# The gated product of a tile ahead of the low part of the next tile's rows, and two PSUM banks for the up projection

## The chip, the cores and the metric

One core of one Trainium2 chip runs the whole program. The metric is the device time of one execution in microseconds, from the first instruction to the last with what lies around them; less is better.

## The reference, cut to what matters

4096 tokens (16 sequences of 256) pass an embedding with a three-tap convolution, one attention layer, and a layer of 16 experts. Every token chooses up to four experts. The expert layer takes most of the time:

```python
h = _L0_tok_ref(x, L0_tok_conv_w)
h = h + _L0_attn_ref(_layernorm(h, axis=-1), W_qk, W_v, b_v)      # 16 x 256 tokens, width 128
...
for e in range(E):                                                # E = 16, hidden width 512
    h = jax.nn.silu(xf @ W1[e]) * (xf @ W3[e])
    out = out + tw[:, e:e + 1] * (h @ W2[e])
```

`xf` are the normalised rows, `tw` the routing weights, which are zero for all but up to four experts of a token.

## The kernel before

The tokens go through the front (embedding, attention, routing) in 8 chunks of 512. The routing of a chunk gives each of its rows up to four places in a buffer `sent` in HBM, which is ordered by expert; GpSimd sends the rows there (`send`, L424). Out of `sent` come 143 tiles of 128 rows, each of one expert, and each passes the expert layer by itself. There are seven stages: the tiles of stage c can be read once chunk c has been sent.

A tile t passes these steps:

- SyncE loads its 128 rows into `xs`, a ring of four (`load_rows`, L353), with the routing weights and the token's number behind the 128 values.
- TensorE transposes them (`transpose_xs`, L1102) into `xs_bank`; ScalarE copies that to `xsT` in a rounded form (the high part, `copy_xsT`, L581); VectorE subtracts the high part from the exact value and stores the low part (`low_of_xs`, L868).
- TensorE makes the gate projection (`gate`) and the up projection (`up`), each of three products with 512 columns, high by high, high by low and low by high (L1106, L1107, L1108 in `product`). Gate writes `gate_bank`, up writes `up_bank`; a PSUM bank holds one result.
- ScalarE takes the silu of gate into `hid` (L570). VectorE copies the row's target number (L876) and multiplies silu, routing weight and up (L879 in `hidden`): this is the gated product.
- TensorE transposes the result in four parts (`transpose_hid`, L1126), ScalarE copies it (L575), TensorE multiplies by W2 (`down`, L1133), ScalarE copies the result (L589), and GpSimd adds it to the sums in HBM by an indirect DMA (`add`, L438).

The work is written as one loop of steps, by hand and the same for each engine, and every engine works through its own list in order; semaphores with counts tie the lists. In step t, TensorE does gate and up of tile t+2, looks up the weights and transposes the rows of tile t+3, then (after a piece of the front, if there is one) down of tile t and the transposition of `hid` of tile t+1. ScalarE does the copy of `hid` of tile t, silu of t+2, the high part of t+3 and the copy of the result of t. VectorE does the low part of t+3, then the gated product of t+2, and then a piece of the front.

The front is cut into 16 pieces a chunk, one behind each tile step. Its routing on VectorE ends in `send_to` (L818), on which GpSimd's sends of that chunk wait. GpSimd has, beside the adds, 16 sends a chunk and, for the early chunks, four gathers of embedding rows (L415). The first tile is computed at about 146 us; from about 519 us on there is no front left, and the steps hold nothing but the tiles.

The waits that the change touches are these. Gate of tile t waits until the low part of t is there and silu of t-1 has read `gate_bank`. Up of tile t waits, through `hid_ready`, until the gated product of t-1 has read `up_bank`. The gated product waits for up and silu of its own tile. `xsT` and `hid` have two parts in turn, by the parity of the tile.

Of the kernel before, what the change touches and what calls it, by code (L numbers as in the profile page):

```python
# [5 lines left out]
F32 = mybir.dt.float32  # L6
# [7 lines left out]
P = 128  # L14
# [31 lines left out]
TILES = TOKENS * SLOTS // P + EXPERTS - 1  # L46
# [5 lines left out]
RING = 4  # L52
# [15 lines left out]
def tower_kernel(nc, ids, embedding, w_qk, w_v_t, b_v, w_route, w_gate, b_route, b_gate, w1, w3, w2, out):  # L68
    ctx = ExitStack()
    with ctx:  # L70
        def sb(name, shape, dt=F32):
            return ctx.enter_context(nc.sbuf_tensor(name, shape, dt))

        def sem(name):
            return ctx.enter_context(nc.semaphore(name))

        bank = [ctx.enter_context(nc.psum_tensor(f"bank{n}", [P, 512], F32)) for n in range(7)]
        gate_bank, up_bank, hid_bank, xs_bank, y_bank, front0, front1 = bank

        sent = nc.dram_tensor("sent", [SENT_ROWS, REC], F32, kind="Internal").ap()  # L80
        sums = [nc.dram_tensor(f"sums{n}", [TOKENS + P, D], F32, kind="Internal").ap() for n in range(2)]
# [114 lines left out]
        xs = sb("xs", [P, RING, REC])  # L196
        xsT = sb("xsT", [P, 2, 2, P], F32R)
        hid = sb("hid", [P, 2, HID])
# [57 lines left out]
        up_done = sem("up_done")  # L256
        gated_ready = sem("gated_ready")
        hid_ready = sem("hid_ready")
# [18 lines left out]
        def chunk(c):  # L277
            return c if 0 <= c < CHUNKS else None
# [4 lines left out]
        def entry(t):  # L283

            return t % (2 * STAGE) if stage_of(t) < STAGES else 2 * STAGE + t - (STAGES - 1) * STAGE
# [8 lines left out]
        def added_by(t):  # L294
            return 16 * (t // 2 + 1)

        def tile_at(k, s):


            t = (k - 1) * STEPS + s - LAG  # L300
            return t if -3 <= t < TILES else None
# [350 lines left out]
        def _(dve):  # L652
# [16 lines left out]
            tt, ts, stt = nc.vector.tensor_tensor, nc.vector.tensor_scalar, nc.vector.scalar_tensor_tensor  # L669
# [196 lines left out]
            def low_of_xs(t):  # L866
                dve.wait_ge(xsT_high, t + 1)
                tt(xsT[:, t % 2, 1, :], xs_bank[:, 0:P], xsT[:, t % 2, 0, :].bitcast(F32),  # L868
                   ALU.subtract).then_inc(xsT_low, 1)

            def hidden(t):
                column = dve.value_load(tile_column[0:1, entry(t):entry(t) + 1], min_val=D, max_val=D + EXPERTS - 1)
                dve.wait_ge(xs_in[t % RING], added_by(2 * (t // RING)))
                if t >= RING:
                    dve.wait_ge(added[t % 2], added_by(t - RING))
                nc.vector.tensor_copy(add_to[:, t % RING:t % RING + 1], xs[:, t % RING, REC - 1:])  # L876
                dve.wait_ge(up_done, t + 1)
                dve.wait_ge(gated_ready, t + 1)
                stt(hid[:, t % 2, :], hid[:, t % 2, :], xs[:, t % RING, bass.ds(column, 1)], up_bank[:, :],  # L879
                    ALU.mult, ALU.mult).then_inc(hid_ready, 1)  # L880

            def tile_step(t):
                if t is None:
                    return
                if t + 3 < TILES:
                    low_of_xs(t + 3)
                if 0 <= t + 2 < TILES:
                    hidden(t + 2)

            for k in range(FIRST, LAST + 1):  # L890
                a, n, r = chunk(k + 3), chunk(k + 2), chunk(k + 1)
                which = slice(0 if a is not None else 1, 2 if n is not None else 1)
                for s in range(STEPS):
                    tile_step(tile_at(k, s))
                    if s == 1 and r is not None:
                        softmaxes(r)
# [52 lines left out]
            for t in steps_after():  # L949
                tile_step(t)  # L950
# [7 lines left out]
        def _(pe):  # L958
# [145 lines left out]
            def product(to, t, which):  # L1104
                high, low = (w[which][:, bass.ds(weights_at[t], HID)] for w in (w_high, w_low))
                mm(to[:, :], xsT[:, t % 2, 0, :], high, start=True, stop=False)  # L1106
                mm(to[:, :], xsT[:, t % 2, 0, :], low, start=False, stop=False)  # L1107
                return mm(to[:, :], xsT[:, t % 2, 1, :], high, start=False, stop=True)  # L1108
# [7 lines left out]
                product(gate_bank, t, 0).then_inc(gate_done, 1)  # L1116

            def up(t):
                pe.wait_ge(hid_ready, t)
                product(up_bank, t, 1).then_inc(up_done, 1)  # L1120

            def transpose_hid(t):
                pe.wait_ge(hid_ready, t + 1)
# [13 lines left out]
            def tile_begin(t):  # L1137
                if t is None:
                    return
                if 0 <= t + 2 < TILES:  # L1140
                    gate(t + 2)
                    up(t + 2)
                if t + 3 < TILES:
                    find_weights(t + 3)
                    transpose_xs(t + 3)
# [9 lines left out]
            for k in range(FIRST, LAST + 1):  # L1155
                a, n, r = chunk(k + 3), chunk(k + 2), chunk(k + 1)
                for s in range(STEPS):
                    t = tile_at(k, s)
# [62 lines left out]
```

## Time and profile before

| | us |
|---|---|
| median of 3 runs | 723.76 (722.17 to 724.7) |
| the profiled execution's own time | 721.28 |
| its span, first to last instruction | 719.6 |
| TensorE busy | 582.6 (81%) |
| VectorE busy | 348.6 (48%) |
| ScalarE busy | 357.4 (50%) |
| GpSimd busy | 387.8 (54%) |

The busy times are shares of the span. A matmul's end in the trace is modelled, so the distances from start to start tell more than the durations, and the text below reads these. An idle time that is put down to "issue" is one for which the profile saw no releaser in front of that very instruction; the wait may stand on a register instruction just ahead of it.

### The profile page before, as it was taken

To read this page: it belongs to the slowest core of one execution; us is meant where nothing else is said; L and a number is where in the kernel's file an instruction comes from. 1 tells how busy PE (TensorE), PEld (TensorE's weight loads), DVE (VectorE), ACT (ScalarE), POOL (GpSimd) and SP (SyncE) were. 2 spreads that over 40 slices of the span, in tenths; PEclk is the share of its full clock that TensorE was granted. 3 is DMA by queue.
4 is the path that set the end of the run, shared out by engine and by line. 5 is a ranking of instruction groups with operands and counts; after the bars stand their busy time and mean duration, and the time that the engine had idled before them with its cause. 6 is when DMAs were issued, how large, how long until landed. Compare 5 with 4: busy or idle time off the path is not lost.

```text
span 719.6 us, 14134 instructions
## 1 busy us (share of the span) xinstructions
PE 582.6 (81%) x3373; PEld 450.4 (63%) x3373; DVE 348.6 (48%) x1242; ACT 357.4 (50%) x819; POOL 387.8 (54%) x328
## 2 busy tenths in 40 slices
PE   3753554579899989998998998998699999999950
PEld 2542343458677876877786676676577777777740
DVE  1378546464566547455746644542533333333313
ACT  2465443165657566555656655443355455455520
POOL 7200744617766775777467577665744445444440
PEclk9788676889999999999999999999999999999985
DMA  6980431224433433343333333344332332332339
GB/s 199 404 267 15 176 112 60 64 53 80 75 71 50 80 70 66 62 96 50 67 57 61 68 62 64 54 74 93 68 42 40 45 44 40 45 43 41 40 45 327
DMA packets 65259, 62.45 MB, mean 87 GB/s; under 512 B 9120, under 2 KB 54432, under 8 KB 65184
## 3 DMA queue, kind: packets, MB, share of 16 engines
q0 software_dynamic: 26736, 25.19, 21.6%
q1 hardware_dynamic: 37296, 34.27, 16.2%
q10 hardware_dynamic: 1152, 2.10, 0.8%
q8 instruction: 35, 0.57, 0.3%
q14 instruction: 40, 0.33, 0.2%
HBM read 33.92 MB, written 27.60 MB: 85 GB/s over the span
## 4 chain that ended last, share of the span: by engine, by line
PE 40%; POOL 17%; issue 16%; DVE 10%; DMA 9%; SPq 4%; ACT 4%; DVEq 1%; POOLq 0%; ACTq 0%
PE bank L1133 11%; POOL sent L424 9%; PE bank L1106 7%; POOL sums L438 5%; PE bank L1107 5%; PE bank L1108 5%; PE bank L1126 4%; PE bank L1102 3%; DMA sums<-y,add_to 3%; POOL taps L415 2%; DMA taps<-embedding,ids_sb 2%; DVE hid L879 2%; DMA xs<-sent 1%; DMA sent<-rows,send_to 1%; DMA w_raw<-sums 1%
## 5 line engine op out<-in xcount | busy, mean ns | idle before, releaser
L438 POOL DMA_INDIRECT sums<-y,add_to x143 | 224.8, 1572 | 175.7 <-ACT y L589 112.9
L424 POOL DMA_INDIRECT sent<-rows,send_to x128 | 126.1, 985 | 120.7 <-DVE send_to L818 83.8
L1133 PE MATMUL bank<-w_sb,hidT 128*128 x1144 | 160.2, 284 | 1.9 <-ACT hidT L575 1.7
L1106 PE MATMUL bank<-w_high,xsT 128*128 x286 | 135.1, 472 | 18.3 <-DVE xsT L868 8.6
L1133 PEld LDWEIGHTS bank<-w_sb,hidT 128*128 128x128 f32 x1144 | 140.8, 193 | 10.3 <-issue 3.0
L868 DVE TENSOR_TENSOR xsT<-bank,xsT 128x128 fp32r<-128x128 f32 x143 | 41.7, 292 | 196.9 <-ACT xsT L581 195.4
L1108 PE MATMUL bank<-w_high,xsT 128*128 x286 | 114.2, 399 | 0.0
L1107 PE MATMUL bank<-w_low,xsT 128*128 x286 | 114.2, 399 | 0.0
L879 DVE SCALAR_TENSOR_TENSOR hid<-hid,xs,bank 128x512 f32<-128x512 f32 x143 | 106.9, 747 | 12.9 <-issue 3.8
L589 ACT COPY y<-bank 128x128 f32<-128x128 f32 x143 | 37.9, 265 | 117.3 <-PE bank L1133 117.2
L570 ACT ACTIVATE hid<-bank 128x512 f32<-128x512 f32 x143 | 85.6, 599 | 20.7 <-PE bank L1108 6.4
L575 ACT COPY hidT<-bank 128x512 f32<-128x512 f32 x143 | 83.9, 587 | 22.9 <-PE bank L1126 22.6
L1106 PEld LDWEIGHTS bank<-w_high,xsT 128*128 128x128 f32 x286 | 54.6, 191 | 63.7 <-issue 62.1
L1126 PE MATMUL bank<-wide,hid 128*128 128x128 f32 x572 | 86.3, 274 | 0.0
L581 ACT CAST xsT<-bank 128x128 fp32r<-128x128 f32 x143 | 38.0, 266 | 88.2 <-PE bank L1102 88.2
L1126 PEld LDWEIGHTS bank<-wide,hid 128*128 128x128 f32 x572 | 67.8, 143 | 0.0
L1108 PEld LDWEIGHTS bank<-w_high,xsT 128*128 128x128 f32 x286 | 54.5, 191 | 12.8
L1102 PEld LDWEIGHTS bank<-wide,xs 128*128 128x128 f32 x143 | 20.2, 141 | 58.6 <-issue 40.6
L1107 PEld LDWEIGHTS bank<-w_low,xsT 128*128 128x128 f32 x286 | 55.0, 192 | 1.4
L1102 PE MATMUL bank<-wide,xs 128*128 128x128 f32 x143 | 43.0, 301 | 14.2 <-DMA xs<-sent 12.0
L876 DVE CAST add_to<-xs 128x1 int32<-128x1 f32 x143 | 22.0, 154 | 64.7 <-issue 62.2
L415 POOL DMA_INDIRECT taps<-embedding,ids_sb x32 | 31.4, 982 | 12.1 <-issue 8.8
(165 smaller groups left out, 601.5 us busy)
## 6 DMA issues: line engine op xcount, KB each, us to landing
xs<-sent SPq DMA_DIRECT2D x143, 72.5 KB
w_raw<-w SPq DMA_DIRECT2D x16, 512.0 KB, 9.7
w_sb<-w SPq DMA_DIRECT2D x8, 512.0 KB, 11.8
w_raw<-sums SPq DMA_DIRECT2D x16, 256.0 KB, 6.2
sums<-y,add_to POOLq DMA_INDIRECT x143
sums<-y SPq DMA_DIRECT2D x1, 2048.0 KB, 18.6
sums<-h SPq DMA_DIRECT2D x8, 256.0 KB, 2.4
sent<-rows,send_to POOLq DMA_INDIRECT x128, 2.4
```

The costliest lines, as they stand in the source:

```text
L415: nc.gpsimd.indirect_dma_start(out=taps_at[c][:, t, :], out_offset=None, in_=embedding[:, :], in_offset=bass.IndirectOffsetOnAxis(ap=ids_s ...
L424: nc.gpsimd.indirect_dma_start(out=sent[:, :], out_offset=bass.IndirectOffsetOnAxis(ap=send_to_of[:, c % 2, s, t:t + 1], axis=0), in_=rows ...
L438: nc.gpsimd.indirect_dma_start(out=sums[t % 2][:, :], out_offset=bass.IndirectOffsetOnAxis(ap=add_to[:, t % RING:t % RING + 1], axis=0), i ...
L570: nc.scalar.activation(hid[:, t % 2, :], gate_bank[:, :], ACT.Silu).then_inc(gated_ready, 1)
L575: nc.scalar.copy(hidT[:, :], hid_bank[:, :]).then_inc(hidT_ready, 1)
L879: stt(hid[:, t % 2, :], hid[:, t % 2, :], xs[:, t % RING, bass.ds(column, 1)], up_bank[:, :], ALU.mult, ALU.mult).then_inc(hid_ready, 1)
L1102: nc.tensor.transpose(xs_bank[:, 0:P], xs[:, t % RING, 0:D], ident).then_inc(xs_transposed, 1)
L1106: mm(to[:, :], xsT[:, t % 2, 0, :], high, start=True, stop=False)
L1107: mm(to[:, :], xsT[:, t % 2, 0, :], low, start=False, stop=False)
L1108: return mm(to[:, :], xsT[:, t % 2, 1, :], high, start=False, stop=True)
L1126: last = nc.tensor.transpose(hid_bank[:, m * P:(m + 1) * P], hid[:, t % 2, m * P:(m + 1) * P], ident)
L1133: last = mm(y_bank[:, 0:D], hidT[:, m * P:(m + 1) * P], w2_sb[:, bass.ds(weights_at[t] + m * D, D)], start=(m == 0), stop=(m == HK - 1))
```

## The change

VectorE's step has its two parts exchanged: the gated product of tile t+2 comes first, then the low part of tile t+3. Up writes two PSUM banks in turn, by the parity of the tile, so that up of tile t waits for the gated product of t-2 and no longer for that of t-1. The eighth bank of PSUM is used for it. No instruction is added or taken away.

```diff
-        bank = [ctx.enter_context(nc.psum_tensor(f"bank{n}", [P, 512], F32)) for n in range(7)]
-        gate_bank, up_bank, hid_bank, xs_bank, y_bank, front0, front1 = bank
+        bank = [ctx.enter_context(nc.psum_tensor(f"bank{n}", [P, 512], F32)) for n in range(8)]
+        gate_bank, up_bank0, up_bank1, hid_bank, xs_bank, y_bank, front0, front1 = bank
+        up_banks = up_bank0, up_bank1
...
-                stt(hid[:, t % 2, :], hid[:, t % 2, :], xs[:, t % RING, bass.ds(column, 1)], up_bank[:, :],
+                stt(hid[:, t % 2, :], hid[:, t % 2, :], xs[:, t % RING, bass.ds(column, 1)], up_banks[t % 2][:, :],
                     ALU.mult, ALU.mult).then_inc(hid_ready, 1)
...
             def tile_step(t):
                 if t is None:
                     return
+                if 0 <= t + 2 < TILES:
+                    hidden(t + 2)
                 if t + 3 < TILES:
                     low_of_xs(t + 3)
-                if 0 <= t + 2 < TILES:
-                    hidden(t + 2)
...
             def up(t):
-                pe.wait_ge(hid_ready, t)
-                product(up_bank, t, 1).then_inc(up_done, 1)
+                if t >= 2:
+                    pe.wait_ge(hid_ready, t - 1)
+                product(up_banks[t % 2], t, 1).then_inc(up_done, 1)
```

On VectorE, two tile steps without front work between them stand like this before (TENSOR_LOAD and ISA read the column of the routing weight into a register; the last two rows of a step are the wait and the gated product):

```order
L868 TENSOR_TENSOR xsT<-bank,xsT 128x128 [waits xsT_high]
L872 TENSOR_LOAD tile_column
L872 ISA x2
L876 CAST add_to<-xs 128x1 [waits added1,xs_in1]
L879 ISA [waits gated_ready,up_done]
L879 SCALAR_TENSOR_TENSOR hid<-hid,xs,bank 128x512
L868 TENSOR_TENSOR xsT<-bank,xsT 128x128 [waits xsT_high]
L872 TENSOR_LOAD tile_column
```

In the changed kernel the same place on VectorE reads as follows, where each line number is one higher:

```order
L873 TENSOR_LOAD tile_column
L873 ISA x2
L877 CAST add_to<-xs 128x1 [waits added1,xs_in1]
L880 ISA [waits gated_ready,up_done]
L880 SCALAR_TENSOR_TENSOR hid<-hid,xs,bank 128x512
L869 TENSOR_TENSOR xsT<-bank,xsT 128x128 [waits xsT_high]
L873 TENSOR_LOAD tile_column
```

The low part, which stood ahead of the register load, now stands right behind the gated product.

On TensorE, the start of a tile step before is this: gate into bank0, up into bank1, the look-up of the next tile's weights, and the transposition of the next rows into bank3.

```order
L1106 ISA [waits gated_ready,xsT_low]
L1106 MATMUL bank0<-w1_high_49,xsT 128x512
L1107 REGISTER_ALU
L1107 MATMUL bank0<-w1_low_51,xsT 128x512
L1108 MATMUL bank0<-w1_high_49,xsT 128x512
L1106 REGISTER_ALU [waits hid_ready]
L1106 MATMUL bank1<-w3_high_50,xsT 128x512
L1107 REGISTER_ALU
L1107 MATMUL bank1<-w3_low_52,xsT 128x512
L1108 MATMUL bank1<-w3_high_50,xsT 128x512
L1097 TENSOR_LOAD tile_weights
L1102 MATMUL bank3<-wide,xs 128x128 [waits xsT_low,xs_in0]
```

In the changed kernel the same step on TensorE writes up into bank2, and the step behind it into bank1 again; its wait has the same name and a count that is one lower:

```order
L1107 REGISTER_ALU [waits hid_ready]
L1107 MATMUL bank2<-w3_high_50,xsT 128x512
L1108 REGISTER_ALU
L1108 MATMUL bank2<-w3_low_52,xsT 128x512
L1109 MATMUL bank2<-w3_high_50,xsT 128x512
L1098 TENSOR_LOAD tile_weights
```

TensorE's list is otherwise the same: nothing moved on it but the bank and the count.

## Rows read from the trace of the kernel before

**Rows 1.** Busy time by engine in the stretch without front work

```profile
core 0: us, PE busy (x) PEld busy (x) DVE busy (x) ACT busy (x) POOL busy (x), PEclk, DMA share, GB/s
519.00:689.00 170.00, 167.93 (x952) 122.72 (x953) 60.34 (x152) 85.72 (x200) 78.63 (x51) 1.00 0.31 42
```

**Rows 2.** Waits of the whole span: us, times, longest

```profile
PEld bank L1106 <- issue: 62.1, 122, 3.8
```

**Rows 3.** Timeline of one step without front work: start us, us, engine, line

```profile
603.06 0.48 PE L1106 MATMUL bank<-w_high,xsT 128*128 x1
603.09 0.75 DVE L879 SCALAR_TENSOR_TENSOR hid<-hid,xs,bank 128x512 f32<-128x512 f32 x1
...
603.93 0.19 PEld L1106 LDWEIGHTS bank<-w_high,xsT 128*128 128x128 f32 x1 [0.37 <-issue]
603.97 0.47 PE L1106 MATMUL bank<-w_high,xsT 128*128 x1
...
604.50 0.40 PE L1108 MATMUL bank<-w_high,xsT 128*128 x1
...
604.85 0.30 PE L1102 MATMUL bank<-wide,xs 128*128 128x128 f32 x1
...
605.19 0.27 ACT L581 CAST xsT<-bank 128x128 fp32r<-128x128 f32 x1 [0.56 <-PE bank L1102]
605.49 0.29 DVE L868 TENSOR_TENSOR xsT<-bank,xsT 128x128 fp32r<-128x128 f32 x1 [1.65 <-ACT xsT L581]
...
606.39 0.48 PE L1106 MATMUL bank<-w_high,xsT 128*128 x1
606.42 0.75 DVE L879 SCALAR_TENSOR_TENSOR hid<-hid,xs,bank 128x512 f32<-128x512 f32 x1
```

**Rows 4.** Timeline of a step whose gated product was early, at 332 us

```profile
331.67 0.75 DVE L879 SCALAR_TENSOR_TENSOR hid<-hid,xs,bank 128x512 f32<-128x512 f32 x1
...
332.40 0.48 PE L1106 MATMUL bank<-w_high,xsT 128*128 x1
...
333.19 0.40 PE L1106 MATMUL bank<-w_high,xsT 128*128 x1
...
333.89 0.27 PE L1102 MATMUL bank<-wide,xs 128*128 128x128 f32 x1
...
335.25 0.48 PE L1106 MATMUL bank<-w_high,xsT 128*128 x1
```

**Rows 5.** Timeline, three pairs: an instruction and what follows its end

```profile
689.04 0.40 PE L1108 MATMUL bank<-w_high,xsT 128*128 x1
689.59 0.75 DVE L879 SCALAR_TENSOR_TENSOR hid<-hid,xs,bank 128x512 f32<-128x512 f32 x1 [1.08 <-PE bank L1108]
...
353.92 0.17 DVE L818 CAST send_to<-place_in 128x16 int32<-128x16 f32 x1
354.01 0.28 DVE L868 TENSOR_TENSOR xsT<-bank,xsT 128x128 fp32r<-128x128 f32 x1
...
153.75 0.29 DVE L868 TENSOR_TENSOR xsT<-bank,xsT 128x128 fp32r<-128x128 f32 x1
...
154.18 0.49 PE L1106 MATMUL bank<-w_high,xsT 128*128 x1 [0.31 <-DVE xsT L868]
```

**Rows 6.** Timeline, first and last of 51 ups from 519 us on

```profile
519.69 0.47 PE L1106 MATMUL bank<-w_high,xsT 128*128 x1 [2.07 <-DVE hid L879]
...
688.50 0.47 PE L1106 MATMUL bank<-w_high,xsT 128*128 x1
```

**Rows 7.** The chain that ended last, two of its pieces: start us, us

```profile
288.24 0.19 DVE send_to L818
...
317.32 3.15 DMA taps<-embedding,ids_sb
```

**Rows 8.** Waits of GpSimd from 354 to 382 us

```profile
POOL sums L438 <- ACT y L589: 5.1, 6, 1.6
```

**Rows 9.** Waits of TensorE's weight loads from 404 to 461 us

```profile
PEld bank L1106 <- issue: 8.2, 14, 1.8
```

**Rows 10.** Timeline of VectorE at 518 us

```profile
518.60 0.15 DVE L876 CAST add_to<-xs 128x1 int32<-128x1 f32 x1 [2.49 <-DMA sums<-y,add_to]
```

## The prediction

> **What bounds the kernel now.** I read the busy time by stretch first. From 519 to 689 us, a quarter of the program with 50 tile steps and no front, TensorE is busy for 167.93 of 170.00 us at the full granted clock, VectorE for 60.34, ScalarE for 85.72 and GpSimd for 78.63 [rows 1]. That looks like a TensorE that can't be helped, but matmul records overlap, so I went on to the starts. The waits of the whole span hold 62.1 us in 122 pieces in which the first weight load of a product group sat idle with no releaser named [rows 2]. The timeline of one step names it. The gated product runs from 603.09 to 603.84, and the first weight load of up follows at 603.93, 0.09 us later, after 0.37 us of idleness [rows 3]. I went through all 143 tiles in the same view: in 117 of them that load starts 0.09 to 0.14 us after a gated product ends. So up waits for the product of the tile before, which must first have read `up_bank`.
>
> Why is the product that late? It stands behind the low part in VectorE's list. The transposition of the next rows starts at 604.85, ScalarE copies it at 605.19, the low part runs from 605.49 to 605.78, and then come the register load, the copy of the target and, at 606.42, the product [rows 3], although its up was finished shortly after 604.90. The ring is up, transposition, ScalarE's copy, low part, product, next up. It takes a whole step: gate starts at 603.06 and 606.39, which is 3.33 us.
>
> A step whose product was early shows what TensorE takes by itself. At 332 us the product ended at 332.42, long before its up. Gate starts at 332.40, up 0.79 later (0.91 in the waiting step), the transposition 0.70 after that (0.88), the next gate 1.36 after that (1.54): together 2.85 us [rows 3, 4]. A late up costs three times: by the wait itself, by 0.18 us at the transposition, whose weight look-up TensorE's sequencer can no longer do ahead, and by 0.18 us behind that. 3.33 less 2.85 is 0.48 us a step.
>
> Before 519 us other things take turns at the end of the chain. Once a chunk it runs from `send_to` (288.24) through GpSimd's sends, adds and gathers to the landing of the embedding rows, whose transfer begins at 317.32 and takes 3.15 us [rows 7]. In such a stretch a quicker tile step only makes TensorE wait longer for the gather.
>
> **The change part by part.** No instruction is added, so all costs are of order and waits.
>
> *The second bank.* Up of t now waits for the product of t-2, which by either order ends over two steps before. This wait is gone for all tiles; what hid the product's 0.75 us on VectorE is TensorE's own work on the transposition and on down.
>
> *The new order.* What is late next is the low part, for which the next gate waits. I count from the start of up's third matmul. The last tile has a product that waited for nothing but its up: the matmul starts at 689.04, the product at 689.59, 0.55 later [rows 5]; it ends at 0.55 + 0.75 = 1.30. Where the low part had its input ready and stood behind another instruction, it started 0.08 us before that one's end (353.92 + 0.17 = 354.09 against 354.01) and took 0.28 [rows 5]. Its input is ready at 0.35 + 0.34 + 0.27 = 0.96 at the latest [rows 3], so it runs from 1.22 to 1.51. A gate that waited for its low part started 0.14 us after it (153.75 + 0.29 = 154.04 against 154.18) [rows 5]: 1.65. From gate to up are 0.79 us [rows 4] and from up to its third matmul 0.53 (603.97 to 604.50) [rows 3], less 0.07 because the second matmul of a group that wasn't held up starts closer: 1.65 + 0.79 + 0.46 = 2.90 us. TensorE's own 2.85 lies just below. I take 2.90, VectorE's new ring, against 3.33; bounds are 2.85 and, if TensorE's sequencer doesn't get its lead back, 2.85 + 0.18 + 0.18 = 3.21.
>
> *The stretch without front.* 51 ups begin at 519.69 to 688.50 [rows 6]: 50 steps of 3.376 us, of which 3.335 is the common one and the rest a few irregular ones that I leave in. Gain: 50 x (3.335 - 2.90) = 21.8 us (bounds 50 x 0.485 = 24.3 and 50 x 0.125 = 6.3).
>
> *The start of that stretch.* At 518.60 VectorE gets an add's completion for which it waited 2.49 us [rows 10]. Then the low part was done and gate too, and up started 1.09 us later (519.69) [rows 6]. Now low part and gate are queued behind: 518.60 + 0.21 + 0.75 - 0.08 + 0.29 + 0.14 = 519.91 for gate and 0.79 more for up, 520.70. Loss: 1.0 us, once.
>
> *The stretches with front.* VectorE's piece of the front starts when both parts of its tile step are done. Before, that was 607.17 - 604.50 = 2.67 us after up's third matmul [rows 3]; now 1.51. So `send_to` can be up to 1.1 us earlier. It is released once a chunk, and in four chunks something that can't be hurried hangs on it in the chain, as at 288.24 [rows 7]: 4 x 1.1 = 4.4 us. From 354 to 382 us the chain goes through TensorE, but GpSimd is close behind: it waited 5.1 us for results in six pieces [rows 8]. A third of that I count as pauses that it makes anyhow, and half of the remaining 3.4 us as room to be gained; I take 1.1 + 1.6 = 2.7. From 404 to 461 us up waited in 14 tiles, 8.2 us in all [rows 9]; at 0.25 us a tile, half of the 0.48 because VectorE's table work and ScalarE's table loads also hold steps there, 3.5 us. Together 10.6 (bounds: 3, if front and GpSimd swallow most of it, and 14).
>
> Sum: 21.8 - 1.0 + 10.6 = 31.4 us off the profiled execution's 721.28, so 689.9. The median of the runs lies 2.5 above that execution; I keep that distance and round for the unknown half of each bound: **693 us**.
>
> The rules of the Trainium skill speak against both halves. The product holds the engine no longer than it runs: the next instruction started 0.08 us before the end of the one ahead [rows 5]. The Trainium skill, page "VectorE: DVE Perf Modes", section "The DRAIN you can't avoid", says that behind each VectorE instruction the pipe drains for about its duration less 266 ns, and nothing starts until then. For a product of 748 ns this would be an estimated 0.48 us; it is a rival below if the drain came on top of the duration, and by the rows it lies within it. On the bank: the same skill, page "TensorE: Matmul & The Clock Gate", section "HAM oscillation — how this bites in real kernels", reports a kernel in which double buffering of PSUM gave no further gain (126.6 to 125.5 us). That kernel waited for DMAs; here the 117 loads of up right behind a product say that the bank is what is waited for.
>
> **The rivals.**
>
> *The sequencer's lead stays lost* (0.17): a wait now stands at gate in place of that at up. If TensorE's sequencer can't do the look-up ahead in the 1.49 us between gate and transposition, the step is 3.21, the stretch gives 6.3, the front 4: 721.3 - 9.3 + 2.5 = 714; half-lost, at 3.05, 703. For it: 0.05 us of slack is so little that gate will wait in most tiles. Against: after a late up, 0.88 us sufficed from its first matmul to the transposition (603.97 to 604.85) [rows 3], and the new wait is 0.79 earlier.
>
> *More than forecast* (0.13): TensorE's own 2.85 us rules, the irregular steps vanish, the front gives 14: 721.3 - 24.3 - 2 + 1 - 14 + 2.5 = 684. Against it: the gathers at 317 us, which hide the early steps.
>
> *Up isn't held by the bank* (0.05), so the change does nothing there: the 0.37 us belongs to the register instruction ahead of up. Then 3.33 stays and the front gives a little: 722. Against it: steps as in rows 4, with the same register instruction and no gap.
>
> *Slower* (0.05): the low part is held behind the product until its pipe is empty, and gate, which was never late, now is. With a hold of h after the product's end the step is 2.98 + h; from h = 0.36 on it is longer than before. At 0.48 it is 3.46, that is 50 x 0.125 = 6.3 us more, and 1.5 at the start of the stretch, with nothing from the front: 721.3 + 7.8 + 2.5 = 732. Against it: 353.92 to 354.01.
>
> **How the numbers follow.** The likeliest case (0.60), VectorE's ring of 2.88 to 3.00 us, gives 688 to 700, and 693 is in its middle. 685 to 711 takes in that case, most of the first rival and part of the second, and leaves out about 2 in 10. A measurement of this kernel tells about 0.3% from no change, 2.2 us. Faster: 0.60 + 0.17 + 0.13 and a little of the third, 0.91; same: 0.04; slower: 0.05.
>
> **What would show it.** Right: from 519 us on gates start 2.88 to 3.0 us apart; up's first load loses its 0.37 us and sits 0.6 us behind gate's; the product starts 0.55 us after up's third matmul and the low part just before its end; TensorE's idle time, if any, stands before gate, with the low part as its releaser. `send_to` is 1 us earlier within its chunk, and the gather at the chunk's start is waited for longer. Wrong: steps of 3.2 with the gap before the transposition still there (the sequencer); a gap between product and low part (the hold); or adds of GpSimd that start on a DMA's completion every time, a bound that I hold to be far, since its 78.63 busy us in 170 are under half.

## The result, and the profile after

The changed kernel takes 703.09 us (700.5 to 705.72, 4 runs) against 723.92 us before: a ratio of 0.972, interval 0.967 to 0.976. In a second comparison, beside the experiments, it was 701.08 against 722.08, ratio 0.970 (0.968 to 0.973). The forecast was 693, range 685 to 711: faster, inside the range, by 21 us and not by 31. The profiled execution took 700.5 us, the fastest of the four; its span is 698.8 against 719.6, and the sum below is made between these two. Ratios and intervals, here and below, leave out a run that is more than 1.5% above the fastest run of the same kernel, which touches two runs of one experiment (the wait filled with products).

Busy time in the stretch without front work, and the waits there (us in total, times, longest), of the changed kernel:

```profile
core 0: us, PE busy (x) PEld busy (x) DVE busy (x) ACT busy (x) POOL busy (x), PEclk, DMA share, GB/s
519.00:669.00 150.00, 146.72 (x956) 128.34 (x955) 55.01 (x151) 85.75 (x200) 77.58 (x50) 1.00 0.34 46
...
DVE add_to L877 <- DMA sums<-y,add_to: 49.7, 43, 2.9
DVE hid L880 <- PE bank L1109: 45.8, 45, 2.4
PEld bank L1107 <- issue: 4.6, 6, 1.2
PE bank L1107 <- DVE xsT L869: 3.3, 5, 1.0
```

The same 50 steps are 20 us shorter than in [rows 1]. The 62.1 us of [rows 2] are 36.9 in 33 pieces over the whole span, and in this stretch 4.6 in 6. One step of it, by start and length:

```profile
604.83 0.49 PE L1107 MATMUL bank<-w_high,xsT 128*128 x1
...
605.62 0.40 PE L1107 MATMUL bank<-w_high,xsT 128*128 x1
...
606.09 0.40 PE L1109 MATMUL bank<-w_high,xsT 128*128 x1
...
606.32 0.27 PE L1103 MATMUL bank<-wide,xs 128*128 128x128 f32 x1
...
606.63 0.75 DVE L880 SCALAR_TENSOR_TENSOR hid<-hid,xs,bank 128x512 f32<-128x512 f32 x1 [1.37 <-PE bank L1109]
...
607.30 0.28 DVE L869 TENSOR_TENSOR xsT<-bank,xsT 128x128 fp32r<-128x128 f32 x1
...
607.72 0.50 PE L1107 MATMUL bank<-w_high,xsT 128*128 x1
```

Up stands 0.79 us behind gate, the product starts 0.54 us after up's third matmul, the low part 0.67 us after the product, the next gate 0.42 after that: 2.89 us a step. In [rows 3] it was 3.33.

I followed the copy of y of all 143 tiles. Between tile 90 and tile 139 the changed kernel gains 19.3 us, and before tile 90 it gains only 1.2: it was 4.5 us ahead at tile 88 and lost 3.3 of them over the two tiles at the start of the stretch. The forecast had 21.8, 10.6 and a loss of 1.0. Three things had to be explained: the missing gain in the front stretches, the start of the stretch, and six late steps. From gate to gate the four longest of these take 3.68, 3.76, 3.97 and 4.09 us, and the six together lie 4.5 us above 2.89.

### The profile page after: what moved, and what is told of

It is laid out like the page before. It is cut to its first block, busy times and chain, and to the rows that moved or that the text cites. A ratio compares the mean times of both kernels' runs of the same rounds, so it can differ in the third digit from the quotient of the medians.

```text
span 698.8 us, 14116 instructions
## 1 busy us (share of the span) xinstructions
PE 547.8 (78%) x3373; PEld 468.6 (67%) x3373; DVE 336.6 (48%) x1242; ACT 356.8 (51%) x819; POOL 387.6 (55%) x328
## 4 chain that ended last, share of the span: by engine, by line
PE 28%; POOL 24%; issue 19%; DMA 12%; DVE 9%; ACT 4%; SPq 3%; DVEq 1%; POOLq 0%; ACTq 0%
POOL sent L425 13%; POOL sums L439 8%; PE bank L1135 8%; DMA sums<-y,add_to 5%; PE bank L1107 4%; PE bank L1109 4%; PE bank L1108 4%; PE bank L1128 3%; POOL taps L416 3%; DMA sent<-rows,send_to 2%; DMA xs<-sent 2%; DMA taps<-embedding,ids_sb 1%; DMA w_raw<-sums 1%; DVE w_low L864 1%; PE bank L1103 1%
## 5 line engine op out<-in xcount | busy, mean ns | idle before, releaser
L1135 PE MATMUL bank<-w_sb,hidT 128*128 x1144 | 153.6, 278 | 1.7 <-ACT hidT L576 1.7
L1107 PE MATMUL bank<-w_high,xsT 128*128 x286 | 130.0, 455 | 29.1 <-DVE xsT L869 29.1
L1109 PE MATMUL bank<-w_high,xsT 128*128 x286 | 116.1, 406 | 0.0
L1108 PE MATMUL bank<-w_low,xsT 128*128 x286 | 115.8, 405 | 0.0
L1107 PEld LDWEIGHTS bank<-w_high,xsT 128*128 128x128 f32 x286 | 55.5, 194 | 45.6 <-issue 36.9
L1109 PEld LDWEIGHTS bank<-w_high,xsT 128*128 128x128 f32 x286 | 55.6, 194 | 13.4
L1103 PE MATMUL bank<-wide,xs 128*128 128x128 f32 x143 | 40.2, 281 | 16.2 <-DMA xs<-sent 16.2
L979 PE MATMUL bank<-taps,wide 128*128 128x256 f32 x32 | 13.3, 506 | 32.2 <-DMA taps<-embedding,ids_sb 21.4
```

The lines of the kernel that those rows point to most:

```text
L1103: nc.tensor.transpose(xs_bank[:, 0:P], xs[:, t % RING, 0:D], ident).then_inc(xs_transposed, 1)
L1135: last = mm(y_bank[:, 0:D], hidT[:, m * P:(m + 1) * P], w2_sb[:, bass.ds(weights_at[t] + m * D, D)], start=(m == 0), stop=(m == HK - 1))
```

## The experiments

All times are medians. Each group of kernels was compared with the kernel before on one chip, each ratio has its 95% interval, and distances inside a kernel are read from one profiled execution of it.

### Which half of the change does it

The first comparison has the two banks alone, the new order alone, both with the new order only from tile 93 on, and the changed kernel again. The first kernel keeps the banks and puts the order back:

```
             def tile_step(t):
+                if t + 3 < TILES:
+                    low_of_xs(t + 3)
                 if 0 <= t + 2 < TILES:
                     hidden(t + 2)
-                if t + 3 < TILES:
-                    low_of_xs(t + 3)
```

> Two banks for up, VectorE's old order (low part, then product). Theory A, that up's wait is all there was to gain and the new order only puts low part and gate behind the product: without it nothing holds TensorE in the stretch without front, gates stand 2.85 us apart (TensorE's own), and the losses of the changed kernel at the start of that stretch and at the steps with ScalarE's table load are gone: 694 us (690 to 698). Theory B, that the product must come first to be early enough and the bank alone only moves the wait: gates 3.2 to 3.33 us apart, 715 to 724.

Measured: 692.48 us against 722.08, ratio 0.957 (0.954 to 0.960). It is the fastest of the four and beats the changed kernel by 8.6 us. Its span is 690.9. In the stretch without front gates stand 2.83 to 2.85 us apart, and no step is late. Gate and up of two neighbouring steps of this kernel:

```profile
599.43 0.48 PE L1107 MATMUL bank<-w_high,xsT 128*128 x1
600.21 0.40 PE L1107 MATMUL bank<-w_high,xsT 128*128 x1
602.26 0.48 PE L1107 MATMUL bank<-w_high,xsT 128*128 x1
603.06 0.39 PE L1107 MATMUL bank<-w_high,xsT 128*128 x1
```

That is TensorE's own step, 2.85 us in [rows 4]. The second bank alone takes the product off the ring. The new order then puts the low part behind it and brings VectorE's ring of 2.89 back.

The second kernel has the new order with one bank, as in the change but without its lines on banks and counts.

> The new order, one bank for up. Theory A: the product ends 1.30 us after up's third matmul, and the gate behind it starts at 1.65, so the wait of up on one bank is always met: same time and the same 2.89 us between gates as the changed kernel, 703 us (within 2). Theory B, that both halves are needed: up still waits, 3.2 us or more between gates, 715 or more.

Measured: 701.74 us, ratio 0.971 (0.969 to 0.972), the same as the changed kernel. With the product early enough, one bank is free in time: from 519 to 669 us the first weight load of a product group sat idle in 6 places only. So the two halves are two cures for one wait. Either alone removes it, the bank brings 29.6 us and the order 20.3, and together they bring what the weaker one does.

The third kernel has two banks and takes the new order from tile 93 on:

```
+PRODUCT_FIRST_FROM = 93
...
+                product_first = t + 2 >= PRODUCT_FIRST_FROM
+                if product_first and t + 2 < TILES:
+                    hidden(t + 2)
                 if t + 3 < TILES:
                     low_of_xs(t + 3)
-                if 0 <= t + 2 < TILES:
+                if 0 <= t + 2 < TILES and not product_first:
                     hidden(t + 2)
```

> Two banks; product first only from tile 93 on, the old order before it. Theory A: up to 518 us as e1, then 2.89 us between gates as in the changed kernel: 2 us above e1, 696 us. Theory C, that the changed kernel's losses before 519 us don't come from the order but from the rest (clock, transfers): 703.

> The changed kernel once more, beside the others on one chip, since its four runs spread from 700.5 to 705.7: 700 to 706, gates 2.89 us apart from 521 us on.

Measured: 699.71 us, ratio 0.969 (0.967 to 0.972), and 701.08 for the changed kernel. At tile 90 the third is 5.1 us ahead of the kernel before, and the banks alone, the same program up to there, 2.6. Two profiled executions of the same code thus lie 2.5 us apart there, which is more than lies between the banks alone and the changed kernel (1.2), so theory C isn't decided. The late steps of 3.3 to 4.1 us are there again from tile 93 on, which is why it missed its number, 696, by 4 us. They belong to the new order, whatever ran before.

### The late steps

VectorE at the late step of 600 us in the changed kernel, GpSimd's scatter-adds around it, and a usual step for comparison:

```profile
595.42 1.55 POOL L439 DMA_INDIRECT sums<-y,add_to  x1 [1.34 <-ACT y L590]
...
600.65 0.15 DVE L877 CAST add_to<-xs 128x1 int32<-128x1 f32 x1 [2.81 <-DMA sums<-y,add_to]
600.86 0.75 DVE L880 SCALAR_TENSOR_TENSOR hid<-hid,xs,bank 128x512 f32<-128x512 f32 x1
601.52 0.28 DVE L869 TENSOR_TENSOR xsT<-bank,xsT 128x128 fp32r<-128x128 f32 x1
601.94 0.50 PE L1107 MATMUL bank<-w_high,xsT 128*128 x1 [0.88 <-DVE xsT L869]
...
605.18 1.55 POOL L439 DMA_INDIRECT sums<-y,add_to  x1 [2.34 <-ACT y L590]
...
608.57 0.15 DVE L877 CAST add_to<-xs 128x1 int32<-128x1 f32 x1 [0.99 <-DMA sums<-y,add_to]
```

The cast ahead of the product may overwrite `add_to` only when the scatter-add of four tiles before has landed. Usually that is 3.39 us after its start (605.18 to 608.57), and the product, which waits for up anyhow, doesn't feel it. Here it was 5.23 us (595.42 to 600.65). Product, low part and gate, queued behind the cast, all came late. In the old order the low part goes first, and this cast runs later: from 525 us on the kernel with the banks alone has no such wait at all.

Three of the four longest late steps are such landings (5.01, 5.22 and 5.33 us behind the start). The fourth, of 3.68 us, goes through the same cast, but there the landing took the usual 3.44 us and the scatter-add itself had started late, 1.76 us after the copy of its y ended, where the one before it started after 0.28, and for that the profile names no releaser:

```profile
540.12 1.55 POOL L439 DMA_INDIRECT sums<-y,add_to  x1 [2.83 <-issue]
...
543.56 0.15 DVE L877 CAST add_to<-xs 128x1 int32<-128x1 f32 x1 [2.53 <-DMA sums<-y,add_to]
```

The next kernel moves the cast behind the low part:

```
-                if t >= RING:
-                    dve.wait_ge(added[t % 2], added_by(t - RING))
-                nc.vector.tensor_copy(add_to[:, t % RING:t % RING + 1], xs[:, t % RING, REC - 1:])
...
+            def put_place(t):
+                if t >= RING:
+                    dve.wait_ge(added[t % 2], added_by(t - RING))
+                nc.vector.tensor_copy(add_to[:, t % RING:t % RING + 1], xs[:, t % RING, REC - 1:]).then_inc(placed, 1)
...
                     low_of_xs(t + 3)
+                if 0 <= t + 2 < TILES:
+                    put_place(t + 2)
```

> The changed kernel, but the cast that puts the tile's row numbers into add_to (line 877), and its wait for the scatter-add of four tiles before, stand behind the low part instead of ahead of the product; SyncE's load of rows and GpSimd's scatter-add wait for it by a semaphore of its own. Theory C (the late steps of the new order, 3.7 to 4.1 us where the others take 2.89, are late landings of the scatter-add, waited for ahead of the product, and through the product by the low part and the next gate): in the stretch without front work no step over 3.1 us, which gives 4.4 us back, and some more in the front stretches, where 47 casts waited 60 us in all: 694 us (690 to 698). Theory D (the late steps come from elsewhere, say from TensorE or the instruction stream): the same few late steps of 3.7 to 4.1 us, 701 us.

Measured: 700.24 us, ratio 0.968 (0.964 to 0.971), no change from the changed kernel. In the trace theory C holds for the steps: from tile 93 to tile 139 none is over 2.96 us. But nearly all are 2.94 or 2.95 now:

```profile
603.26 0.40 PE L1116 MATMUL bank<-w_high,xsT 128*128 x1
...
603.86 0.75 DVE L880 SCALAR_TENSOR_TENSOR hid<-hid,xs,bank 128x512 f32<-128x512 f32 x1 [1.93 <-PE bank L1116]
```

The product starts 0.60 us after up's third matmul, not 0.54. That no cast stands right ahead of it any more may be why; it wasn't tested. It makes 2.5 us over 46 steps, against 4.5 won back. In the front stretches the kernel lost: at tile 88 it is 1.1 us behind the kernel before, where the changed kernel is 4.5 ahead, and the start of the stretch, below, brings the two level again. That the late steps come through the cast's wait ahead of the product is shown. Why a landing or a scatter-add is late at times isn't, and my number for the whole, 694, was wrong: the time is the one that theory D gave.

### Where the front stretches' gain goes

The banks alone, although faster in every plain step, are 0.5 us ahead of the kernel before at tile 7 and 3.2 us behind it at tile 8. There TensorE waits for the gather of the embedding rows. In the kernel with two banks alone, TensorE's embedding products at 190 us, and the windows around them:

```profile
190.00 1.22 PE L979 MATMUL bank<-taps,wide 128*128 128x256 f32 x2 [2.92 <-DMA taps<-embedding,ids_sb]
...
core 0: us, PE busy (x) PEld busy (x) DVE busy (x) ACT busy (x) POOL busy (x), PEclk, DMA share, GB/s
184.00:187.00 3.00, 3.00 (x17) 2.46 (x15) 2.49 (x12) 2.64 (x5) 2.09 (x4) 1.00 0.45 70
187.00:190.00 3.00, 0.08 (x1) 0.00 (x1) 2.25 (x12) 1.98 (x9) 2.50 (x2) 0.85 0.45 133
190.00:196.00 6.00, 6.00 (x23) 5.46 (x23) 0.63 (x1) 0.27 (x1) 1.95 (x2) 0.50 0.24 48
```

TensorE was idle for 2.92 us, and behind that the granted clock was 0.50, the lower level of 1.2 GHz, for six microseconds. The kernel before waited 1.31 us at this place and ran on at full clock. Three kernels take this up. The first has two banks and the old order and moves the second group of embedding products one step later, the second, also with two banks and the old order, keeps TensorE busy during the wait, and the third moves the group in the kernel before.

```
-                    if s == 0 and a is not None:
-                        for b in range(BC):
-                            embed(a, b)
+                    if s == 0 and a is not None:
+                        embed(a, 0)
                     if s == 1 and n is not None:
                         transpose_probs(n, 0)
+                    if s == 1 and a is not None:
+                        embed(a, 1)
```

> Two banks with the old order (692.5 us), and the second group of embedding products of each chunk stands one step later in TensorE's order, behind the next tile's gate and up. Theory E (what the two banks gained in the front stretches is lost where TensorE waits for the gather at a chunk's start, 2.9 to 3.3 us three times, and by the clock of 1.2 GHz behind the first two of these waits, 2.6 and 1.6 us): the step of tiles 8, 24 and 40 falls from 12.1, 11.2 and 9.9 us to about 7 to 8 us, and the whole to 684 us (681 to 688). Rival F (the front's own chain holds these steps, the wait only shows it): the steps shrink by under 1 us, 691 to 693 us.

The second adds, ahead of that wait:

```
+                if b == 1 and c >= 3:
+                    for _ in range(11):
+                        mm(to[:, 0:SEQ], ident, wide[:, 0:SEQ], start=True, stop=True)
```

> Two banks with the old order, and ahead of the wait for the gather TensorE makes 11 products of 128x256 whose result is overwritten, about 2.4 us of work; nothing else is moved. It tells the clock from the wait. Theory E: the wait's end stays where the gather lands, and behind it the clock stays at its upper level, so 2.6 us at tile 8 and 1.6 us at tile 24 come back: 688 us. Rival G (the lower clock behind the wait costs nothing that lasts): 692 us. A third outcome, if the extra products hold the gate up: over 694 us.

> The kernel before with only the second group of embedding products moved one step later. Its waits for the gather are 1.3, 1.6 and 1.6 us and the clock did not fall behind them. Theory E: these 4.4 us come back: 718 us (716 to 720). Rival F: 722 us, no change.

Measured: the first 694.27 us, ratio 0.961 (0.958 to 0.964); the second 697.44 us, with six runs from 690.28 to 700.94, ratio 0.960 (0.956 to 0.965); the third 722.82 us, ratio 1.000 (0.998 to 1.002). None is faster than its parent. In the first the step of tile 8 fell from 12.10 to 5.46 us, better than asked, and five steps on everything was lost again. TensorE's first transposition of the next stage's rows, in this kernel:

```profile
205.88 0.96 POOL L425 DMA_INDIRECT sent<-rows,send_to  x1 [0.30 <-issue]
207.14 1.61 POOL L439 DMA_INDIRECT sums<-y,add_to  x1 [0.31 <-issue]
209.06 1.58 POOL L439 DMA_INDIRECT sums<-y,add_to  x1 [0.30 <-issue]
209.70 2.54 SPq L354 DMA_DIRECT2D xs<-sent  x3
211.60 0.48 PE L1103 MATMUL bank<-wide,xs 128*128 128x128 f32 x1 [3.33 <-DMA xs<-sent]
```

The wait had moved there, and the low clock with it: the granted clock is 1.00 from 190 to 196 us and 0.50 from 211.6 to 215.

In the second, the 11 products are 22 matmuls in the trace and took 4.91 us, twice what I had reckoned and 2 us more than the wait that they were to fill, so its time can't tell the theories apart. Its profile, of a run of 700.73 us, tells of the clock alone. They did hold the clock: the embedding products behind them took 0.59 us a pair, not 1.22. Then the wait of 3.14 us came at the same transposition, at 213.39, and the clock fell there, to 0.50 from 213 to 216. The theory of the gather and the clock describes where the time is seen, not what sets it. That is rival F, a chain of the front's own.

The xs rows above name it. Those rows can be loaded only when the chunk's last send has landed, and in the kernel with the later embedding products GpSimd issues almost without a pause from `send_to` to that send. Its waits between 226 and 277 us there:

```profile
POOL sent L425 <- issue: 4.6, 15, 0.3
POOL sums L439 <- issue: 3.7, 12, 0.4
POOL taps L416 <- issue: 1.2, 4, 0.3
POOL sums L439 <- ACT y L590: 0.8, 1, 0.8
POOL sent L425 <- DVE send_to L819: 0.5, 1, 0.5
```

All but 1.3 us are the 0.3 us between two issues. From `send_to` to the chunk's last send stand 11 additions of 1.6 us, 16 sends of 1.0 and 4 gathers of 1.0, each with 0.3 ahead: some 47 us of each chunk of about 65.5 us. The piece measures 47.4 us in this kernel. It isn't without pauses in the others: in the kernel before (222.6 to 272.1 us) it holds 3.5 us of waits for y, in four additions, and 0.7 for a landing besides, and in the changed kernel (224.5 to 274.8 us) 4.6 us of waits for y, in five. The chain that ended last points there too: 24% of the changed kernel's lies on GpSimd, 17% of the kernel's before.

To test it, the gathers leave GpSimd. These kernels leave the look-up out, and the first 512 rows of the table stand in for the tokens' own:

```
-                    if s in (12, 15) and k >= -1 and chunk(k + 4) is not None:
-                        gather(k + 4, (12, 15).index(s))
...
+            def take_rows(c, b):
+                sp.wait_ge(scores_done, nth(0 if c == RINGED else c - 1, b))
+                for t in range(2 * b, 2 * b + 2):
+                    sp.dma_start(taps_at[c][:, t, :], embedding[t * P:(t + 1) * P, :]).then_inc(gathered_late[b], 16)
```

> Leaves out the look-up of the embedding rows for the chunks from the fourth on: SyncE copies the first 512 rows of the table into taps by plain transfers at the same places of the program, so that GpSimd issues four indirect transfers less for each chunk (its rows: 1.0 us each and 0.3 between them, 5.2 us a chunk). All else is the kernel with two banks and the old order (692.5 us). Theory H (between the `send_to` of one chunk and the last row sent for it GpSimd issues without a pause, some 47 us of each 65.7 us, and the load of the next stage's first rows waits for that: GpSimd's queue sets the chunk's period, and what the tile steps gain in front work becomes a wait for the gather or for xs): each of the four or five chunks becomes some 4 to 5 us shorter, 672 us (665 to 680). Rival I (GpSimd's queue only shows the pace of the tile steps, which TensorE or VectorE set): only the waits for the gather go, 3 us a chunk at most and given back at the tile five steps on, as the kernel with the later embedding products showed: 690 us (687 to 693).

> The same part left out, on the kernel before. There GpSimd did wait about 1 us for y at four of its additions in the same 49 us, so the tile steps bound with it. Theory H: about 2 us a chunk, 714 us (709 to 718), clearly less than it brings with two banks. Rival I: 722 us or, if the wait for the gather (1.5 us a chunk) comes back whole, 716 us, and then the gain with two banks is no larger than here.

> The same part left out, on the changed kernel. Theory H: the steps that the new order shortened in the front stretches show once GpSimd has room, some 4 us a chunk: 684 us (678 to 690), but not as far as with the old order and two banks, since the low part stands behind the product and the cast behind a landing. Rival I: 698 us (695 to 701).

| kernel | as it is | without the look-ups | gain | tile 0 to 56, gain |
|---|---|---|---|---|
| before | 722.97 | 716.75, ratio 0.989 (0.985 to 0.994) | 6.2 | 5.2 |
| changed | 701.08 | 687.19, ratio 0.953 (0.948 to 0.958) | 13.9 | 8.8 |
| two banks alone | 692.48 | 676.61, ratio 0.935 (0.931 to 0.940) | 15.9 | 12.2 |

The last column is the time between the copies of y of tiles 0 and 56, three chunks with look-ups, in the profiled executions. The same 5.2 us of GpSimd's work a chunk is worth 1.7 us a chunk before, 2.9 in the changed kernel and 4.1 with two banks. The distances from one `send_to` to the next say the same: over the three chunks from 157 us on they shrink by 1.7, 3.0 and 4.1 us a chunk (means: 65.5 to 63.9, 65.9 to 62.9, 66.2 to 62.1). Rival I asked for 690 us with two banks and for no more gain there than on the kernel before. So GpSimd's queue is a bound of each chunk, and the more so the quicker the tile steps are. It isn't the only one, since of the 5.2 us at most 4.1 come back, and in the changed kernel only 3. Two things went at once here, the issues and the landing for which TensorE waited, and these kernels don't tell them apart. My numbers were 3 to 5 us too low, the order right. (The last two kernels as they are come from the first comparison, whose kernel before took 722.08 us, within 1 us of this one.)

The last kernel is a whole one, the later embedding products with GpSimd's order changed in the fourth step of each chunk:

```
-                    if t is not None and t >= 1:
+                    if t is not None and t >= 1 and s != 3:
                         add(t - 1)
                     if s < 4 and chunk(k) is not None:
                         for n in range(2):
                             send(k, 8 + 2 * s + n)
+                    if t is not None and t >= 1 and s == 3:
+                        add(t - 1)
```

> A whole kernel: two banks, old order, the later embedding products (694.3 us), and in the fourth step of each chunk GpSimd issues its last two sends ahead of that step's scatter-add instead of behind it. The last send of each chunk then stands 1.9 us earlier in the queue (an addition takes 1.6 us and 0.3 before it). Theory H: the first rows of the next stage are loaded 1.9 us earlier, four times, and every chunk is 1.5 to 1.9 us shorter: 687 us (684 to 690). Rival I, or a wait for the later addition that eats it: 694 us (692 to 696).

Measured: 691.41 us, ratio 0.955 (0.950 to 0.959). Its parent had 0.961 (0.958 to 0.964). The wait of TensorE for the next stage's first rows shrank at three of the four places. Two of them:

```profile
211.24 0.33 PE L1105 MATMUL bank<-wide,xs 128*128 128x128 f32 x1 [0.61 <-DMA xs<-sent]
...
274.35 0.33 PE L1105 MATMUL bank<-wide,xs 128*128 128x128 f32 x1 [1.06 <-DMA xs<-sent]
```

They were 3.33 and 2.85 us in the parent. The third fell from 3.33 to 0.64, and the fourth stayed (1.43 and 1.51). The whole gained 2.9 us by the medians and 4.3 by the ratios, whose intervals overlap, where 7 were expected. It can't be told from the banks alone with their 0.957. The trace shows where the rest went. From one `send_to` to the next the parent takes 66.4, 64.9 and 65.5 us and this kernel 62.8, 64.7 and 64.9. In the last two of these the piece up to the last send is 1.8 us shorter, as meant, and the piece from there to the next `send_to` 1.2 to 1.6 longer. So an earlier last send alone isn't enough. What holds the second piece stays open.

## Why the prediction was right, and where it was wrong

**Up is held by the product of the tile before: right.** Either half of the change takes the 0.37 us of [rows 3] away, and the forecast of 693 us missed by 10 because of the terms further down.

**TensorE's own step of 2.85: right.** It is the step of the kernel with the banks alone. What I hadn't drawn from it is that the second bank reaches it without the new order. I costed the two edits as one, and the better kernel was one half alone.

**VectorE's ring of 2.90: right, 2.89.** The terms 0.55 and 0.14 from [rows 5] measured 0.54 and 0.14, and the low part starts 0.08 us before the product's end, as from `send_to` there. The rows from which the 0.08 was taken had an instruction of 0.17 us ahead, not one of 0.75, so it was luck in part that it held. The rival of the drain that comes on top is out. The Trainium skill, page "VectorE: DVE Perf Modes", section "The DRAIN you can't avoid", would put an estimated 0.48 us of drain behind this product; the same section says, which the prediction left out, that an instruction that isn't held starts earlier. By these rows the low part started 0.67 us after the start of a product that ran 0.75. What the Trainium skill reports of double buffering of PSUM in one kernel (page "TensorE: Matmul & The Clock Gate", section "HAM oscillation — how this bites in real kernels", 126.6 to 125.5 us) doesn't carry over: here the second bank alone gave 4.3%.

**The sequencer's lead: kept.** From gate to the transposition are 1.49 us (604.83 to 606.32), which the rival doubted.

**The stretch without front, 21.8 forecast, 19.3 measured.** The size was off by what I had "left in", the irregular steps. They grew from 2 to 4.5 us, because the wait for a scatter-add's landing, which stood behind the low part, now stands ahead of it. I listed what the product is queued in front of, and not what it is itself queued behind.

**The start of that stretch: this term was too small, 1.0 forecast, 3.3 measured over tiles 89 and 90.** There the changed kernel has:

```profile
515.31 0.15 DVE L877 CAST add_to<-xs 128x1 int32<-128x1 f32 x1 [6.34 <-DMA sums<-y,add_to]
...
516.62 0.79 PE L1107 MATMUL bank<-w_high,xsT 128*128 x1 [2.61 <-DVE xsT L869]
...
518.06 0.63 PE L1107 MATMUL bank<-w_high,xsT 128*128 x1
```

The mechanism is the forecast one: a landing, then product, low part and gate in line behind it. But gate waited 4.92 and 2.61 us in two neighbouring steps, and the clock fell. From gate to up is 1.44 us instead of 0.79, in each of the two. With the banks alone this place shows a gain of 1.9 us. That the clock makes 1.3 of the missing 2.3 us is read from these rows and wasn't tested apart. The first of the two waits of gate is in every kernel (3.54 us before, 4.21 with the banks alone, 4.67 with the cast last). The second is in none of these three, and it is the cast's: counted from the end of the last send, y of tile 90 comes after 9.2 us in the changed kernel, 7.1 before, and 4.6 both with the banks alone and with the cast last. So the loss belongs to the cast ahead of the product, and not to the low part behind it.

**The front stretches: this step failed, 10.6 forecast, 4.5 measured at tile 88 and nothing up to tile 56.** The text said that `send_to` can be up to 1.1 us earlier, four times, and that the room of [rows 8] would give 1.6 more. The first half of that came true: from a chunk's last send to the next `send_to` are 16.2 us where they were 17.1. `send_to` and the last send of that chunk, before and in the changed kernel:

```profile
222.61 0.17 DVE L818 CAST send_to<-place_in 128x16 int32<-128x16 f32 x1
...
271.10 0.95 POOL L424 DMA_INDIRECT sent<-rows,send_to  x1 [0.30 <-issue]
```

```profile
224.53 0.17 DVE L819 CAST send_to<-place_in 128x16 int32<-128x16 f32 x1
...
273.80 0.96 POOL L425 DMA_INDIRECT sent<-rows,send_to  x1 [0.31 <-issue]
```

This piece was 48.5 us and is 49.3 now, and with it the gain is gone. In [rows 7] the next `send_to` was at 288.24, and now it is at 289.97; from 157 to 354 us three chunks took 196.6 us before and take 197.8 now. I had named this queue of sends, adds and gathers, and took it for something that only moves with its start. It holds 47 us of GpSimd's own issues, so that no more than its few pauses can be won there, and these didn't shrink: 4.2 us before, 4.6 now. Why they didn't, while the steps of tiles 16 to 23 took 25.4 us instead of 26.0, stays open. I had also read GpSimd's 78.63 busy us of 170 in the stretch without front [rows 1] and called a bound by its adds far; that says nothing of the front stretches. The gather's landing, too, hangs on this queue. From 404 to 461 us, where no gathers are left in the queue, the 3.5 us of [rows 9] came as forecast: the copy of y gained 3.65 us from tile 59 to 76.

In the front stretches the new order has small prices of its own as well. At the steps in which ScalarE loads a table, the product waits for silu, and now the next gate with it:

```profile
352.48 0.75 DVE L880 SCALAR_TENSOR_TENSOR hid<-hid,xs,bank 128x512 f32<-128x512 f32 x1 [0.45 <-ACT hid L571]
...
353.56 0.49 PE L1107 MATMUL bank<-w_high,xsT 128*128 x1 [0.77 <-DVE xsT L869]
```

What they cost in all stays open.

## What to carry to other kernels

When a change cures one wait in two ways, cost each alone: the cheaper one may be the better, and the other may bring its own queue along. Before a consumer is moved ahead, list every wait that it carries, that of a landing first, because all that now stands behind it inherits them. A busy share over the whole kernel, or in a calm stretch, says nothing of a queue elsewhere: count the issues between two events of the chain, with the gaps between them.

## What was not expected of the hardware

- Behind TensorE's idle time of 2.92 us the granted clock was 0.50 for six microseconds, and an embedding pair took 1.22 us instead of 0.60. After a wait of 1.31 us at the same place, in the kernel before, it stayed at 1.00. The copy of y came 5.53 us behind that wait's end, and 2.94 in the kernel before, so a wait that was 1.6 us longer cost 2.6 us more behind it. Kept busy, TensorE kept its clock there and lost it at the next wait of 3.14 us.
- A scatter-add of 128 rows is known as landed 3.4 us after its issue begins, but not always: of the 92 casts of the changed kernel that waited for one, 81 started 3.3 to 4.0 us after that begin, 7 after 4.1 to 4.5 and 4 after 5.0 to 5.3. The trace doesn't show why.
- Where GpSimd waits for nothing it has 0.30 us between two indirect transfers, a quarter of what a send costs it (0.96 + 0.30).
- A 128x256 f32 product on TensorE is recorded as two matmuls of about 0.22 us each at full clock (11 products, 22 matmuls, 4.91 us).
